# Second layer of a graph network: keys loaded slot by slot, and a selection in one operation

**Profiler page.** The page is one execution under the profiler, slowest core; times in us unless marked ns, Lnnn a source line. Parts: engine busy times, 40 slices in busy tenths (PEclk is TensorE's granted clock), DMA queues, the critical chain, the costliest instruction groups (busy, mean ns, idle before and its releaser), DMA issues.

```text
span 8648.4 us, 162918 instructions
## 1 busy us (share of the span) xinstructions
PE 7258.8 (84%) x40723; PEld 4996.9 (58%) x40723; DVE 5782.8 (67%) x14145; ACT 3107.1 (36%) x13307; POOL 4801.0 (56%) x5139
## 2 busy tenths in 40 slices
PE   6888888888888888878888888888888888888887
PEld 5777677767767777644445544444454454445444
DVE  6666666666666666667676777767777677777766
ACT  2222222222222222244444444444444444444444
POOL 5665656666665656645555555555555555555554
PEclk9999999999999999878888888888888888888888
DMA  3111111111111111111111111111111111111111
GB/s 88 25 26 25 26 25 26 26 25 25 26 26 25 26 26 26 30 36 26 26 27 26 27 26 26 27 24 26 27 26 25 26 27 26 27 25 26 27 26 27
DMA packets 319019, 241.67 MB, mean 28 GB/s; under 512 B 110946, under 2 KB 315138, under 8 KB 318358
## 3 DMA queue, kind: packets, MB, share of 16 engines
q0 software_dynamic: 161024, 82.77, 6.8%
q1 hardware_dynamic: 157016, 154.84, 6.6%
q10 hardware_dynamic: 954, 3.81, 0.2%
HBM read 235.56 MB, written 5.46 MB: 28 GB/s over the span
## 4 chain that ended last, share of the span: by engine, by line
PE 33%; DVE 23%; issue 23%; another core or an unknown queue 15%; DVEq 6%; DMA 1%; SPq 0%; ACT 0%; POOL 0%; POOLq 0%; ACTq 0%
PE w_ps L748 22%; DVE prod L1239 4%; PE hp_ps L858 3%; DVEq L1032 3%; PE w_ps L758 2%; PE w_ps L827 2%; DVE t L1246 2%; DVE p L1227 2%; DVE reduced_sb L1203 2%; DVE z L1278 2%; DVE reduced_sb L1204 1%; DVE acc L1039 1%; DVE prod L1250 1%; DVE vsh L1220 1%
## 5 line engine op out<-in xcount | busy, mean ns | idle before, releaser
L502 POOL DMA_INDIRECT z<-h_table,idx x5032 | 4757.0, 945 | 3761.7 <-issue 1628.8
L748 PE MATMUL w_ps<-parts,pick 128*128 128x448 f32 x11662 | 2755.9, 389 | 309.6 <-issue 235.2
L748 PEld LDWEIGHTS w_ps<-parts,pick 128*128 128x128 f32 x11662 | 2283.4, 200 | 586.6 <-issue 373.2
L604 ACT ACTIVATE z<-z,squares 128x32 f32<-128x32 f32 x3125 | 798.0, 311 | 2768.4 <-issue 2467.5
L858 PE MATMUL hp_ps<-parts,pick 128*128 128x448 f32 x5432 | 1603.1, 444 | 146.7 <-DVE squares L1271 141.1
L858 PEld LDWEIGHTS hp_ps<-parts,pick 128*128 128x128 f32 x5432 | 1169.7, 228 | 569.6 <-issue 247.9
L655 ACT ACTIVATE hid<-w_ps,b_sb 128x256 f32<-128x256 f32 x782 | 370.2, 473 | 2601.4 <-remote 1181.8
L827 PE MATMUL w_ps<-w_sb,hid 64*128 64x256 f32 x6256 | 1098.1, 451 | 159.7 <-issue 158.9
L1049 DVE TENSOR_TENSOR pick<-sc_ps,feat 128x896 fp32r<-128x896 f32 x833 | 889.6, 1089 | 50.0 <-issue 47.3
L827 PEld LDWEIGHTS w_ps<-w_sb,hid 64*128 64x128 f32 x6256 | 629.0, 207 | 445.3 <-issue 397.7
L1271 DVE TENSOR_TENSOR squares<-hp_ps,group_hot 128x448 f32<-128x448 f32 x388 | 242.5, 625 | 918.3 <-remote 854.6
(11 more groups left out here) (98 smaller groups left out, 5101.4 us busy)
## 6 DMA issues: line engine op xcount, KB each, us to landing
z<-h_table,idx POOLq DMA_INDIRECT x5032
feat<-key_table SPq DMA_DIRECT2D x337, 192.0 KB
ft_sh_sb<-in_ft_sh SPq DMA_DIRECT2D x391, 144.0 KB
feat<-key_table SPq DMA_DIRECT2D x210, 64.0 KB
rel_sb<-in_dst_t SPq DMA_DIRECT2D x2, 1564.0 KB, 7.1
h_table<-big SPq DMA_DIRECT2D x10, 280.0 KB
idx_all<-in_src_t SPq DMA_DIRECT2D x1, 1534.0 KB
squares<-in_ew_t SPq DMA_DIRECT2D x1, 1532.5 KB
```

The source lines that it names most:

```text
L502: pool.indirect_dma_start(z[:, r, u, :], None, rows, bass.IndirectOffsetOnAxis(ap=idx[:, r, u:u + 1], axis=0)).then_inc(z_in[r], 16)
L604: last = nc.scalar.activation(z[:, r, u, :], z[:, r, u, :], ACT.Copy, scale=ew_all[:, bass.ds(n * G + u, 1)])
L748: mm = pe.matmul(fold_ps[:, pick_banks[k], 0:NC * D], pick[:, k, blk, :], parts[:, t, :, blk, :], start=(blk == 0 and t == 0), stop=(blk = ...
```

**Old kernel.**

- median of three runs: 8637.47 us (8621.34 to 8647.43)
- profiled execution: 8650.29 us, span 8648.4 us
- TensorE matmul busy: 7258.8 us (84%)
- VectorE busy: 5782.8 us (67%)
- ScalarE busy: 3107.1 us (36%)
- GpSimd busy: 4801.0 us (56%)
- chain that ended last: TensorE 33%, VectorE 23%, issue 23%, unknown 15%, DMA 1%

**Reference program.**

```python
h = jnp.maximum(_layernorm(x, axis=-1), 0.0)
x = x + _L0_gnn_ref(h, edge_index, edge_weight)        # msgs = h[src] * e;  segment_sum
h = jnp.maximum(_layernorm(x, axis=-1), 0.0)
x = x + _L1_gnn_ref(h, edge_index, edge_attr_4, edge_attr_32, W1, b1, W2, b2, si_w0, si_w1)
# second layer, per edge:
h = relu(edge_feat @ W1 + b1); w = (h @ W2 + b2).reshape(e, 4, 8, 8)
m0 = 0.25 * (einsum('ei,eio->eo', s_e * sh0, w_000) + C110 * einsum('eim,em,eio->eo', v_e, sh1, w_110))
m1 = 0.25 * (einsum('ei,em,eio->eom', s_e, sh1, w_011) + einsum('eim,eio->eom', v_e * sh0, w_101))
out = segment_sum(m0, m1 over dst) + self-interaction
```

**Modification.** The keys of each slot get a load and a semaphore of their own, issued in each even supertile once the pick before it in that slot is made. The selection compares the group numbers and multiplies in one operation of VectorE, where two operations stood, and TensorE's wait counts one step instead of two.

```diff
@@ -220,7 +220,6 @@
         key = feat
         picked_ps = hp_ps[:, 0:NC * D]
         key1 = feat
-        group1_hot = sb("group1_hot", [P, NC])
         group1_prod = squares[:, 0:NC * D].rearrange("p (d c) -> p d c", d=D)
         group_hot, group_of = sb("group_hot", [P, NC]), sb("group_of", [P, NPE])
         key_group = key_low.bitcast(I32)
@@ -254,7 +253,8 @@
         table_in = sems("table_in", 2)
         pick_ready, picked, group_step, selected = (
             sem(n) for n in ("pick_ready", "picked", "group_step", "selected"))
-        keys1_in, table1_in, split1_act, split1_dve = sem("keys1_in"), sem("table1_in"), sem("split1_act"), sem("split1_dve")
+        keys1_in = sems("keys1_in", PEG)
+        table1_in, split1_act, split1_dve = sem("table1_in"), sem("split1_act"), sem("split1_dve")
         pick1_ready, picked1, group1_step, selected1 = (
             sem(n) for n in ("pick1_ready", "picked1", "group1_step", "selected1"))
 
@@ -456,23 +456,21 @@
                     pair = s // 2 if s is not None else b * (R1 // 2) + r // 2
                     sp.dma_start(ft_sh_sb[:, r // 2, :], ft_sh[pair]).then_inc(ft_in[r // 2], 16)
 
-                def load_keys1(first, count):
-                    sp.dma_start(key1[:, 0:count, :], key_dram[bass.ds(first, count)].rearrange("s a e -> a s e")
-                                 .to_broadcast([P, count, P])).then_inc(keys1_in, 16)
-                if s == R1 - 1:
+                def load_key1(t, entry):
+                    sp.dma_start(key1[:, t:t + 1, :], key_dram[bass.ds(entry, 1)].rearrange("s a e -> a s e")
+                                 .to_broadcast([P, 1, P])).then_inc(keys1_in[t], 16)
+                if s == R1 // 2:
                     sp.wait_ge(turned, GR)
                     sp.wait_ge(h_out, 32 * CH * NR)
                     load_blocks(h1_dram, 0, N // P).then_inc(table1_in, 16)
                     if N % P:
                         load_last_block(h1_dram).then_inc(table1_in, 16)
-                    load_keys1(KEYS0 + R1 // 2, PEG)
-                if r == R1 - 2 and (s is None or s >= R1):
-                    first = (b + 1) * (R1 // 2) + KEYS0
-                    count = PEG if s is None else min(PEG, (S1 - (s - r + R1) + 1) // 2)
-                    if count > 0:
-                        sp.wait_ge(pick1_ready, nth(b, r) + 1)
-                        sp.nop(nofuse=True)
-                        load_keys1(first, count)
+                    for t in range(PEG):
+                        load_key1(t, KEYS0 + R1 // 2 + t)
+                if on_pe(r) and (s is None or 4 <= s < S1 - R1 - 2):
+                    sp.wait_ge(pick1_ready, b * (R1 // 2) + (r // 2 - 1))
+                    sp.nop(nofuse=True)
+                    load_key1((r - 4) % R1 // 2, b * (R1 // 2) + (KEYS0 + r // 2 + 4))
             supertiles(sp, R1, load1, written_out=1, count=S1)
             wide_loads(1, [(ft_sh_sb[0:2 * D, 0, 0:HALF1], ft_sh[:, :, 0:HALF1].rearrange("s (q k) e -> (s q) k e", q=2)),
                            (ft_sh_sb[:, 0, HALF1:HALF1 + G1 * 4], sh_one)])
@@ -852,7 +850,7 @@
                     if not on_pe(r):
                         pe.wait_ge(pick1_ready, i + 1)
                         if s is None or s > 3:
-                            pe.wait_ge(group1_step, i * 2)
+                            pe.wait_ge(group1_step, i)
                     for blk in range(GB // 2, GB) if on_pe(r) else range(GB // 2):
                         for p in range(2):
                             mm = pe.matmul(picked_ps, pick[:, t, blk, :], parts[:, p, :, blk, :],
@@ -1253,7 +1251,7 @@
             def make_pick1(b, r, s):
 
                 t = r // 2
-                dve.wait_ge(keys1_in, (b + 1) * 16)
+                dve.wait_ge(keys1_in[t], (b + 1) * 16)
                 if s is None or s >= R1:
                     dve.wait_ge(picked1, nth(b, r) + 1)
                 nc.vector.tensor_tensor(pick[:, t], rows_ps.unsqueeze(2).to_broadcast([P, GB, P]),
@@ -1262,19 +1260,17 @@
 
             def select_group1(b, r):
 
-                i, v, done = nth(b, r, 3), (r + 3) % R1, nth(b, r, 3) * 2
-                nc.vector.tensor_tensor(group1_hot[:], iota_sb[:, 0:NC], group_of[:, bass.ds(b * (R1 // 2) + (KEYS0 + (r + 3) // 2), 1)].to_broadcast([P, NC]),
-                                        ALU.is_equal).then_inc(group1_step, 1)
+                i = nth(b, r, 3)
+                group = group_of[:, bass.ds(b * (R1 // 2) + (KEYS0 + (r + 3) // 2), 1)]
                 dve.wait_ge(picked1, i + 1)
-                dve.wait_ge(group1_step, done + 1)
-                by_group = picked_ps.rearrange("p (c d) -> p d c", d=D)
-                nc.vector.tensor_tensor(group1_prod, by_group, group1_hot[:].unsqueeze(1).to_broadcast([P, D, NC]), ALU.mult
-                                        ).then_inc(group1_step, 1)
+                nc.vector.scalar_tensor_tensor(
+                    group1_prod, iota_sb[:, 0:NC].unsqueeze(1).to_broadcast([P, D, NC]), group,
+                    picked_ps.rearrange("p (c d) -> p d c", d=D), ALU.is_equal, ALU.mult).then_inc(group1_step, 1)
 
             def sum_groups1(b, r):
 
                 i, v = nth(b, r, 3), (r + 3) % R1
-                dve.wait_ge(group1_step, i * 2 + 2)
+                dve.wait_ge(group1_step, i + 1)
                 nc.vector.tensor_reduce(z[:, v, GT1, :], group1_prod, AX, ALU.add
                                         ).then_inc(selected1, 1)
 
```

**Forecast.** In the second layer VectorE and TensorE were taken to lead by turns. From 8637 us, 106 us for key waits and 15 us for the fused selection were subtracted, giving 8516 us, range 8420 to 8640 us.

**Outcome.** The edit cost 3.4% of the run time.

The changed kernel took 8931.95 us (median of 8 runs, 8926.87 to 8941.77), the kernel before 8642.45 us on the same chips: a ratio of 1.0338, 95% interval 1.0325 to 1.0352. The profiled execution's span is 8940.0 us, against 8648.4 us.

A forecast was written before the change was run, and what follows sets the result against it.

The forecast's parts named there:

- That the waits for keys would vanish: Second layer, VectorE before the pick: 115 waits for keys, 193.3 us, expected to vanish with a load per slot.
- The size of the fused operation: VectorE's selection at L1271: the fused operation estimated at about 690 ns, against 625 ns for the operation it replaces.
- the sum had 34 us: Selection on VectorE: dropping the 152 ns comparison, less the longer fused operation, nets 0.09 us each, 34 us.
- The step that failed: Selection at L1271: 854.6 us of waits with an unknown releaser expected to stay, as no matmul is changed.
- The 15 us counted for the fused selection: Selection at L1271: of 34 us net saving, 15 us counted, since many hide behind the long waits before it.
- The rival: Selection at L1271: key waits move into its stalls, fused operation takes 0.85 us, 64 us more, about 8700 us; slower 0.07.
- counting 55% of a wait as gain: Key waits before VectorE's pick: 55% of 193.3 us, 106 us, counted as shortening the time.

**Why the prediction was wrong.**

The main cause: the change took away the waits for keys, as intended, and VectorE then stood longer at the next step, where it waits for TensorE's signal. While GpSimd's gathers are in flight, most of these signals came late, by up to 5 us after the matmul's recorded end and in few cases nearly 7 us; without gathers none did. The idle time of VectorE before the pick fell from 380.4 to 5.0 us; before the selection it rose from 918.3 to 1632.1 us. With the gathers left out of the second layer, the change made the kernel faster, 7157.93 against 7450.49 us; with them it made it slower, 8931.95 against 8642.45 us. So the gathers decide the sign; by which path they hold the signals back was not tried.

- **That the waits for keys would vanish was right**: 193.3 us became 4.2 us. That they lie in part on the path held only where TensorE's signals were on time: without gathers, removing them and fusing the selection brought 293 us.
- **The size of the fused operation was right**: estimated at 690 ns from one of 128x512 that took 751 ns, measured at 680 ns in the changed kernel, against 152 + 625 ns for the two before. (Scaling 751 ns by the elements alone gives 657 ns, so the working behind 690 is not as stated.) VectorE's busy time fell by 32 us, where the sum had 34 us.
- **The step that failed** is that the 854.6 us of waits at the selection with an unknown releaser would stay, since "no matmul is changed". They became 1519.0 us. No matmul had to change: the waits depend on when VectorE arrives and when the gathers run, and the change moved both. In the kernel before, the pick that waited about 1.8 us for its keys was followed by a selection that waited 0.53 us on the mean, where the other two of a turn waited 2.98 and 3.59 us. Without that key wait all three wait 4.1 to 4.3 us. In the stretch read closely the key wait delayed VectorE's message and so stopped the gathers for 1.36 us, and two signals of TensorE, due at 6448.10 and 6449.92, arrived at 6450.54 and 6450.64, just before the gathers went on at 6450.78. Paying 1.8 us had spared 3.7 us.
- **The 15 us counted for the fused selection were not there.** With the selection changed alone the kernel took 8715.1 us, 94 us more than before on the same chip, though the operations are shorter: the waits moved from the selection to the pick, and both together rose from 1298.7 to 1449.9 us.
- **The rival named the right place and too small a price.** The prediction's way to slower had the removed waits move into the stalls at the selection, but one for one, and put the rest of the loss on a fused operation of 850 ns: about 8700 us. The waits came back nearly twofold, 714 for 375 us, and the operation took 680 ns. With the loads changed alone the kernel took 8883.04 us, 262 us more than before on the same chip.
- **The range** (8420 to 8640 us) rested on counting 55% of a wait as gain. With the signals late, none of it was gained.

How the loop closes can be read from another stretch, of the changed kernel. VectorE's message, the product that frees a slot of gathered rows, lets GpSimd issue its gathers, one every 1.25 us. TensorE's signals, due at 6417.68 and 6419.07, get through at 6422.8, 1.8 us after the last gather's issue ends at 6420.96. Only then can VectorE go on to its next message, and the gathers start again at 6425.71. Counted from GpSimd's instructions, from 4300 us on, seven gathers followed one another with starts less than 1.7 us apart 178 times before and 321 times after. Runs of three and of four, 141 each before, are gone after. Such breaks alone do not make a kernel fast: with the selection changed alone, runs of three and four made up most of the gathers, and it was 94 us slower than before.

What stays open: why a pause of another kind does not do the same. A needless operation of 1.75 us in place of the key wait, once a turn, won back only part (1.0247 times the time before, instead of 1.0338), and one ahead of each pick lost more (1.0725). In both, VectorE met the late signals before the pick or the needless operation instead. Nor was it tried whether the issuing on GpSimd or the traffic of its gathers holds the signals back.

**What to carry to other kernels.**

When a chain has waits whose releaser the profile can't name, compare the recorded end of the producer with the moment the consumers start, and see what all the late releases have in common, before pricing any other wait beside them. Before counting a removed wait as gain, ask whether the next signal that engine needs will be there; here the next one was held back, and the time went to it nearly twofold. Leaving out one suspected engine's work in both kernels is a cheap test: when the verdict turns round, that engine's work is what decides, though not yet which part of it.

**What the runs showed of the hardware.**

- TensorE's signals were late only around gathers issued by GpSimd: 61% and 67% of them in the kernels before and after, none of the 235 and 252 that were due more than 2.5 us after the last gather's start, and none of 2,896 without gathers. (With a pause at each pick 3 of 344 such signals were late, by 0.5 to 0.6 us.) VectorE's and ScalarE's own signals stood within 13 ns of the recorded ends in the same stretches. Without the gathers the changed kernel took two supertiles in about 8.8 us instead of 13.2 us. The recorded end of a matmul is no proof that its consumer could have started: in the changed kernel ScalarE's L653 began 3.8 us after the recorded end of the L815 that it waits for.
- The Trainium skill, "Perfetto Trace Analysis", section "Tensor Engine Instruction (MATMUL, LD_WEIGHTS)", says that the profiler computes a matmul's end time from its size and a delay for SBUF, and that the signal is sent once PSUM has acknowledged that all bytes are written. The traces here agree that the two differ, by up to 5 us in the stretch shown.
- After such a wait TensorE went on at half clock, 1.2 GHz: in the changed kernel six matmuls of L856 took 2.58 us from 6423.60, after an idle time of 3.15 us, at a granted clock of 0.50 (6423.60 to 6426.20). Six at 6410.68 took 1.49 us at a granted clock of 1.00 (6410.65 to 6412.20).

```profile
6410.68 1.49 PE L856 MATMUL hp_ps<-parts,pick 128*128 128x448 f32 x6
...
6423.60 2.58 PE L856 MATMUL hp_ps<-parts,pick 128*128 128x448 f32 x6 [3.15 <-DVE squares L1266]
```

- The fused operation of 128x448 with a scalar from SBUF and one input from PSUM took 659 to 680 ns; the plain one of that size took 624 ns.
- The Trainium skill, "VectorE: DVE Perf Modes", section on the TRN2 errata, gives (N + 151) / 0.96 ns for a float32 addition of two tensors. The estimates by that formula are 624 ns for 448 elements, 691 ns for 512 and 1757 ns for 1536. The multiplication of 448 and the comparison of 1536 agree, with 624 and 1758 ns; the operation of 512 at L1237 took 672 ns, 3% less, and the fused one of 448 lies 6 to 9% above the formula.
